# Value patterns of 128 rows for the first two heads, and three activation tables loaded by one-element activations

**Profile.** The page is one execution under the profiler, slowest core; times in us unless marked ns, Lnnn a source line. Parts: engine busy times, 40 slices in busy tenths (PEclk is TensorE's granted clock), DMA queues, the critical chain, the costliest instruction groups (busy, mean ns, idle before and its releaser), DMA issues. The chain is left out here.

```text
span 651.2 us, 11301 instructions; the slowest of 8 cores (639.4 to 651.2 us)
## 1 busy us (share of the span) xinstructions
PE 540.9 (83%) x4178; PEld 319.0 (49%) x4178; DVE 463.6 (71%) x886; ACT 304.3 (47%) x706; POOL 261.8 (40%) x291
## 2 busy tenths in 40 slices
PE   6899898899998888895477769999998477889993
PEld 4534444454454445562233336788644211257883
DVE  7445899999999993756999994678352899623211
ACT  4450492761670001617555650632224599964540
POOL 5874799989767640204666650111300000000000
PEclk9755899999999998998699999999759755598997
DMA  6000300000000001930000000000160000000000
GB/s 147 13 1 13 132 14 14 2 13 14 2 14 14 1 2 44 270 102 1 0 1 1 1 1 1 2 0 1 33 228 1 0 1 1 1 1 0 1 1 12
DMA packets 10872, 17.86 MB, mean 27 GB/s; under 512 B 4321, under 2 KB 9410, under 8 KB 10050
## 3 DMA queue, kind: packets, MB, share of 16 engines
q1 hardware_dynamic: 10818, 17.15, 9.3%
HBM read 15.45 MB, written 0.19 MB: 24 GB/s over the span
## 5 line engine op out<-in xcount | busy, mean ns | idle before, releaser
L794 POOL TENSOR_TENSOR phz_driven<-phz_u,phz_drive 128x736 f32<-128x736 f32 x64 | 103.3, 1620 | 29.6 <-PE ps L583 25.1
L599 PE MATMUL ps<-phz_back,ident 64*64 64x184 f32 x1024 | 57.0, 338 | 15.1 <-DVE phz_z L953 14.7
L583 PE MATMUL ps<-phz_driven,ident 64*64 64x184 f32 x1024 | 60.4, 351 | 6.4 <-POOL phz_driven L794 4.1
L914 DVE TENSOR_TENSOR_SCAN ps<-phz_decays,ps 128x400 f32<-128x400 f32 x64 | 63.7, 995 | 2.6
L571 PE MATMUL ps<-phz_v_rows,phz_lane_pick 32*128 32x367 f32 x128 | 62.4, 578 | 1.4 <-DVE phz_u L911 1.3
L1353 POOL TENSOR_TENSOR ssm_h<-ssm_u,ssm_b_lane 128x734 f32<-128x734 f32 x31 | 50.6, 1634 | 25.8 <-DVE ssm_hc L1420 19.8
L928 DVE TENSOR_TENSOR phz_back<-ps,phz_turn 128x736 f32<-128x736 f32 x64 | 59.1, 924 | 2.2
L2020 PE MATMUL ps<-wave_wav,wave_pick 128*32 128x367 f32 x256 | 41.2, 790 | 21.2 <-ACT wave_wav L2045 21.2
L583 PEld LDWEIGHTS ps<-phz_driven,ident 64*64 64x64 f32 x1024 | 35.2, 139 | 44.4 <-issue 22.7
L196 ACT ACTIVATE phz_prod<-phz_turn,phz_starts 128x46 f32<-128x46 f32 x224 | 52.0, 333 | 9.3 <-POOL phz_turn L133 9.3
L1431 DVE TENSOR_TENSOR_SCAN ssm_h<-ps,ssm_h 128x734 f32<-128x734 f32 x32 | 53.6, 1678 | 0.8 <-POOL ssm_h L1353 0.8
(11 more groups left out here) (436 smaller groups left out, 999.6 us busy)
## 6 DMA issues: line engine op xcount, KB each, us to landing
moe_w<-in_moe_w SPq DMA_DIRECT2D x4, 2048.0 KB
moe_w<-in_moe_w SPq DMA_DIRECT2D x2, 1024.0 KB, 6.1
phz_drive<-phz_drive SPq DMA_DIRECT2D x16, 92.0 KB, 2.3
phz_wk<-in_wk_w SPq DMA_DIRECT2D x1, 512.0 KB
phz_wq<-in_wq_w SPq DMA_DIRECT2D x1, 512.0 KB
moe_gamma<-in_moe_gamma SPq DMA_DIRECT2D x1, 512.0 KB
moe_b<-in_moe_b SPq DMA_DIRECT2D x1, 512.0 KB
tok_w<-in_tok_kernel SPq DMA_DIRECT2D x1, 256.0 KB, 3.4
```

The source lines that it names most:

```text
L583: ins = nc.tensor.matmul(rows_of_blocks()[to * HALF:(to + 1) * HALF, x, :, :, TERMS:].rearrange("p a k c -> p k a c"), g.ident[rows, rows] ...
L599: ins = nc.tensor.matmul(out[to * HALF:(to + 1) * HALF, :].rearrange("p (a c) -> p a c", c=SPAN), g.ident[rows, rows], back[n % 2][rows, x ...
L794: nc.gpsimd.tensor_tensor(driven[n % 2][:, :, :, :], u[h % 2][:, :, c * SPAN:(c + 1) * SPAN].unsqueeze(1).broadcast_to(shape), g.drive_tab ...
L914: nc.vector.tensor_tensor_scan(g.ps[:, STATE_BANK, 0:2 * SCANNED], decays[n // SPANS % 2][:, :, :, :].rearrange("p t k c -> p (t k c)"), b ...
```

**Old kernel.**

| | us |
|---|---|
| median of 3 runs | 650.27 (649.23 to 650.57) |
| the profiled execution | 653.06 |
| its slowest core's span (core 2) | 651.2 |
| its fastest core's span (core 5) | 639.4 |

**Computes.**

```python
# first attention: 8 heads of width 32; v = x @ wv.T + b, split in heads
kv = jnp.einsum('blhi,blhj->blhij', k, v)
conv = ifft(fft(filt) * fft(kv))[:, :length]          # a decaying, turning sum over the frames
conv_with_past = conv + last[:, None] * prog[None] * ph[None, None]
out_h = jnp.einsum('blhi,blhij->blhj', q, conv_with_past.real)
# first ffn: 16 experts, each takes its top frames
affinity = softmax(einsum('bsd,de->bse', x, gate_weight)).transpose(0, 2, 1)
h = gelu(einsum('bekd,edh->bekh', x_in, w1) + b1)
# second ffn: top two of 8 experts, a layer norm on each expert's output
y = _layernorm(xf + h, gamma[e], beta[e])             # with a square root
# third ffn: sine and cosine of 64 phases from each of the 128 channels
sin_theta, cos_theta = _lookup_sin_cos(x[..., None, :] / wavelength + B_param)
```

**Change tried.** The patterns for heads 0 and 1 (`head_pick`) now have all 128 rows, zero outside the head's own 32 rows, so the matmuls of these two heads (16 of them, each of two records in the trace) contract over 128 rows of `v_rows` and not over 32. VectorE lays these two patterns, and ScalarE lays the old `lane_pick`, for the heads 2 to 7, at step 1. In three places ScalarE gets a one-element activation ahead: a gelu after the exponential of the first ffn, a square root after that of the second (only where it has the norms), and a sine ahead of the layer of sines.

```diff
@@ -217,7 +217,6 @@
         w2 = s.sb("w2", [DIM, TAPS // 2 + 1, DIM])
         bias = s.sb("bias", [DIM, 1])
         scale, v, vn, th = (s.sb(n, [DIM, FRAMES]) for n in ("scale", "v", "vn", "th"))
-        own_row = s.sb("own_row", [DIM, WIDTH])
         re_im, last = (s.sb(n, [DIM, 2, LANE_TILES]) for n in ("re_im", "last"))
         mag2, inv, t0 = (s.sb(n, [DIM, LANE_TILES]) for n in ("mag2", "inv", "t0"))
         norm = LayerNorm(nc, g, s, g.hidden, g.normed)
@@ -369,8 +368,9 @@
             tt(v[:, :], v[:, :], th[:, :], ALU.mult).then_inc(y_ready, 1)
 
             dve.wait_ge(cleared, 4)
-            done(nc.vector.tensor_reduce(own_row[:, :], g.ident[:, :].rearrange("p (h j) -> p j h", j=WIDTH), AX_X, ALU.add))
-            lay_on_lanes(nc.vector.tensor_copy, g.lane_pick, own_row)
+            nc.vector.tensor_reduce(g.own_row[:, :], g.ident[:, :].rearrange("p (h j) -> p j h", j=WIDTH), AX_X, ALU.add)
+            for k in range(2):
+                lay_on_lanes(nc.vector.tensor_copy, g.head_pick[k], g.ident[:, k * WIDTH:(k + 1) * WIDTH])
             norm.vector(dve)
         g.chapter.last_added = norm.ready
 
@@ -508,11 +508,12 @@
         v_rows = [s.sb(f"v_rows{group}", [DIM, FRAMES]) for group in range(2)]
         near_same = s.sb("near_same", [DIM, 2, FRAMES])
         near_last = s.sb("near_last", [DIM, 2, ODD])
-        (pads_set, k_filled, k_read, q_filled, q_read, rows_filled, rows_read, late_rows_read, v_filled, u_done, drive_done, decay_ready,
+        (pads_set, k_filled, k_read, q_filled, q_read, rows_filled, rows_read, late_rows_read, picks_laid, v_filled, u_done, drive_done, decay_ready,
          scanned, carry_step, turned, z_ready, q_done, summed, out_copied, projected, table_step,
          levels_ready, odd_made, odd_ready, drives_made, added, paired, near_step,
          same_done, same_summed, same_out, last_summed, last_out, drives_ready, crossed_even, crossed_odd) = (s.sem(n) for n in (
-             "pads_set", "k_filled", "k_read", "q_filled", "q_read", "rows_filled", "rows_read", "late_rows_read", "v_filled", "u_done", "drive_done",
+             "pads_set", "k_filled", "k_read", "q_filled", "q_read", "rows_filled", "rows_read", "late_rows_read", "picks_laid",
+             "v_filled", "u_done", "drive_done",
              "decay_ready", "scanned", "carry_step", "turned", "z_ready", "q_done", "summed", "out_copied", "projected",
              "table_step", "levels_ready", "odd_made", "odd_ready", "drives_made", "added", "paired",
              "near_step", "same_done", "same_summed", "same_out", "last_summed", "last_out",
@@ -564,11 +565,14 @@
             def fill_v(n):
                 h, t = divmod(n, TILES)
                 group, k = divmod(h, HEAD_GROUP)
-                rows = slice(k * WIDTH, (k + 1) * WIDTH)
                 if t == 0:
                     pe.wait_ge(rows_ready[group], 1)
+                    if h == 2:
+                        pe.wait_ge(picks_laid, 1)
+                rows = slice(k * WIDTH, (k + 1) * WIDTH) if h > 1 else slice(0, DIM)
+                pick = (g.lane_pick if h > 1 else g.head_pick[k])[rows, t, :]
                 wait_from(pe, u_done, n - 1 if n < TILES else n)
-                nc.tensor.matmul(g.ps[:, v_bank(n), 0:FRAMES], g.lane_pick[rows, t, :], v_rows[group][rows, :],
+                nc.tensor.matmul(g.ps[:, v_bank(n), 0:FRAMES], pick, v_rows[group][rows, :],
                                  start=True, stop=True).then_inc(v_filled, 1)
 
             def add_blocks(n):
@@ -756,6 +760,8 @@
             for n in range(steps):
                 h, c = divmod(n, SPANS)
                 pair, at = divmod(n, 2 * SPANS)
+                if n == 1:
+                    lay_on_lanes(nc.scalar.copy, g.lane_pick, g.own_row).then_inc(picks_laid, 1)
                 if c == 1 and 1 <= h < HEADS - 1:
                     spread_decay(h + 1)
                 if c == 1 and h + 2 < HEADS:
@@ -1048,6 +1054,7 @@
         probs = s.sb("probs", [DIM, CHUNKS, experts])
         aff_t, left = (s.sb(n, [96, FRAMES]) for n in ("aff_t", "left"))
         best8 = s.sb("best8", [96, 8])
+        gelu_first = s.sb("gelu_first", [DIM, 1])
         gate_parts, aff_parts, aff_mid = (s.sb(n, [96, FRAMES], BF16) for n in ("gate_parts", "aff_parts", "aff_mid"))
         aff_rest, gates = s.sb("aff_rest", [96, FRAMES]), s.sb("gates", [experts, FRAMES])
         hid = s.sb("hid", [DIM, experts, FRAMES])
@@ -1124,6 +1131,7 @@
             norm.scalar(act)
             act.wait_ge(shifted, 1)
             nc.scalar.activation(probs[:, :, :], probs[:, :, :], ACT.Exp).then_inc(exps_ready, 1)
+            nc.scalar.activation(gelu_first[:, :], g.eps5[:, :], ACT.Gelu_apprx_tanh)
             act.wait_ge(turned, 1)
             nc.scalar.copy(left[:, :], g.ps[0:96, TURN_BANK, 0:FRAMES]).then_inc(left_ready, 1)
             for e in range(experts):
@@ -1576,6 +1584,8 @@
                                ).then_inc(rows_copied, 1)
             act.wait_ge(gap_ready, 1)
             nc.scalar.activation(e2[:, :], m2[:, :], ACT.Exp).then_inc(exp_ready, 1)
+            if with_norm:
+                nc.scalar.activation(g.root_first[:, :], g.eps6[:, :], ACT.Sqrt)
             for e in range(1, experts):
                 read_up(e)
                 if e == 2:
@@ -1982,7 +1992,7 @@
         s = Stage(nc, ctx, "wave", g.chapter)
         w_t, b_t = s.sb("w_t", [DIM, waves]), s.sb("b_t", [DIM, waves])
         half_pi = s.sb("half_pi", [DIM, 1])
-        silu_first = s.sb("silu_first", [DIM, 1])
+        silu_first, sin_first = s.sb("silu_first", [DIM, 1]), s.sb("sin_first", [DIM, 1])
         idx = [s.sb(f"idx{p}", [DIM, four + direct, EVEN], I32) for p in range(IDX_RING)]
         fold = [s.sb(f"fold{p}", [DIM, folded, EVEN]) for p in range(FOLD_RING)]
         wav = [s.sb(f"wav{p}", [DIM, 2 * four, EVEN]) for p in range(WAV_RING)]
@@ -2033,6 +2043,7 @@
         def _(act):
             norm.scalar(act)
             act.wait_ge(prep, 1)
+            nc.scalar.activation(sin_first[:, :], half_pi[:, :], ACT.Sin)
             for b in range(batches):
                 act.wait_ge(index_ready, b + 1)
                 wait_from(act, used, b - WAV_RING + 1)
@@ -2265,7 +2276,9 @@
             g.kbias, g.qbias = sb1("phz_kb", [DIM, HEADS]), sb1("phz_qb", [DIM, HEADS])
             g.obias, g.wout = sb1("phz_ob", [DIM, 1]), sb1("phz_wout", [DIM, 2, DIM])
             g.row_pick = sb1("phz_row_pick", [DIM, 2 * DIM - PER_TILE])
+            g.own_row = sb1("phz_own_row", [DIM, WIDTH])
             g.lane_pick = sb1("phz_lane_pick", [DIM, TILES, DIM])
+            g.head_pick = [sb1(f"phz_head_pick{k}", [DIM, TILES, DIM]) for k in range(2)]
             column_rows = g.d["wout_w"].rearrange("(h c j) k f -> c h j k f", h=HEAD_GROUP, c=4)
             column_rows = [column_rows[column] for column in range(4)]
             half = DIM // 2
```

**After the run.** New time over old: 0.9803, so faster.

The changed kernel takes 638.52 us, median of 10 runs; the kernel before took 650.93 us beside it. The ratio is 0.9803 with a 95% interval of 0.979 to 0.9816. The profiled execution took 638.08 us; its slowest core is core 0 with 636.2 us, and the spans of the eight lie between 630.2 and 636.2 us.

What follows compares the result with a forecast made beforehand. The prediction took the head of the first attention to wait for TensorE at half clock. From 650.3 us it took 11 for the clock and 1.3 for the sine, and added 0.5 for the root: 638.5 us, range 633 to 647.

Steps and rivals of the forecast that it cites:

- The main cause: First attention: 16 early fills of 128 rows count as more work, keeping TensorE's clock up or restoring it soon; saves 11 us.
- made of narrow products alone: First attention: the low-clock stretch consists of 32-row fills and 64 x 64 products; no separate size.
- the 128-row query product: First attention, slowest core: the low clock ended only after a step with this product; no separate size.
- The size of that step, 11 us: Head of first attention: 10 to 12 us from five steps, about 3 from eight fills, 3 lost to a clock drop.
- the first five steps: First attention: 27.2 us falls to 15 to 17 us at 3.0 to 3.7 us each, saving 10 to 12 us.
- the eight fills ahead of them: Before the first attention's first five steps: 128-row fills save about 3 us more.
- One fall of the clock: Wait for the first key and query products: the clock may drop once, put at 3 us lost.
- The sine's load: Ahead of the layer of sines: the sine table leaves the path, saving 1.3 us.
- The gelu's load: First ffn: the early gelu table gives nothing, as VectorE's search for the top frames lasts longer.
- The root's load: Second ffn: the load moves from beside the statistics to delay the second expert's activations, plus 0.5 us.
- The patterns fit where they were put: VectorE's extra patterns fit its 1.35 us wait ahead of the norm; ScalarE's copies fit into a wait.

**Why the prediction was right, and which of its steps missed.**

**The main cause: the clock of TensorE follows the rows here.** The prediction was that TensorE sat at half clock early in the first attention because its products used 32 of the array's rows, and that the early fills (the products that spread the value rows over the lanes) would hold the clock up if they had 128. That is what the 12.4 us (650.9 to 638.5) are, for the larger part: with every other part of the change kept and the fills cut back to 32 rows the kernel took 647.7 us, so the rows bring about 9 us. With 64 rows it took 641.3 us, and with 128 rows for the first head alone 643.1 us. Time at half clock between 26 and 74 us was 29.9 us a core in the kernel before, 30.5 with 32 rows, 16.1 with 128 rows for the first head alone, 11.7 with 64 rows and 2.1 with 128 (means of eight cores). The sixth scan, the first one after the five slow steps, started at a median of 66.9 us before, 64.5 with 32 rows and 55.8 with 128. The added rows have weights of zero: they change nothing in the sum and take no time of their own. A 32-row fill at full clock took 0.88 us for its two records in the kernel before, and a 128-row one takes 0.88 us after. The Trainium skill, "TensorE: Matmul & The Clock Gate", section "Why this matters for your kernels", says that a single product over 32 rows takes as long as one over 128; the traces agree. The same section advises keeping TensorE busy without a break to have the clock released, and here the traces part from it. On the slowest core of the kernel before, TensorE was busy in all of the 12 us from 54 to 66 and stayed at half clock:

```profile
54.00:58.00 4.00, 4.00 (x16) 1.77 (x20) 0.54 (x1) 0.57 (x1) 0.00 (x0) 0.50 0.00 0
58.00:62.00 4.00, 4.00 (x38) 2.14 (x34) 3.12 (x5) 0.00 (x0) 3.29 (x3) 0.50 0.00 0
62.00:66.00 4.00, 4.00 (x31) 2.10 (x24) 3.09 (x5) 0.00 (x0) 1.78 (x2) 0.50 0.29 61
```

With the fills cut back to 32 rows it was busy 94% of the time from 42 to 66 us on the slowest core and stayed at half clock too.

**What the rows do not explain.** The stretch at half clock wasn't made of narrow products alone, as the prediction read it: on that core it also held four key and query products of 128 rows. Fills of 32 rows don't bring the clock down wherever they stand: on the same core of the kernel before, the steps from 74 to 240 us, with one such fill each, ran at a granted clock of 1.00. Nor was the 128-row query product needed for the rise, as the prediction had it: on the slowest core of the kernel with its fills cut back to 32 rows, the clock was up from 65.8 us on and that product came at 66.3. What brings the clock back up wasn't tried, nor whether more products in place of more rows would hold it.

**The size of that step, 11 us, was nearly right, by errors that offset each other.** The prediction took 10 to 12 us from the first five steps and 3 us from the eight fills ahead of them, and gave 3 back for one fall of the clock. The steps gave less. From the first scan to the sixth the slowest core went from 27.2 to 21.5 us, which is 5.7 us; a core that had no fall at all needed 19.6 us, not the 15 to 17 forecast. The two steps that have two fills took 4.9 and 5.5 us, not 3.7, even at full clock. TensorE's timeline on a core without a fall (core 5 of the kernel after), in the second of the two:

```profile
43.27 0.89 PE L575 MATMUL ps<-phz_v_rows,phz_head_pick 128*128 128x367 f32 x2
45.93 0.89 PE L575 MATMUL ps<-phz_v_rows,phz_head_pick 128*128 128x367 f32 x2 [1.78 <-DVE phz_u L917]
46.65 0.78 PE L553 MATMUL ps<-normed,phz_wk 128*128 128x367 f32 x2
47.36 0.89 PE L587 MATMUL ps<-phz_driven,ident 64*64 64x184 f32 x16
48.07 0.81 PE L603 MATMUL ps<-phz_back,ident 64*64 64x184 f32 x16
48.80 0.89 PE L575 MATMUL ps<-phz_v_rows,phz_head_pick 128*128 128x367 f32 x2
```

TensorE waited 1.78 us for VectorE's product to free the bank before the second fill; the two fills are a chain of fill and product, not work laid beside the scan, and the clock can't shorten VectorE's part of it. In the other direction, the stretch from the first fill to the first scan shrank by 4.2 us on the slowest core, from 13.9 to 9.8: the eight fills gave 2.2 us (8.3 to 6.1, where 3 were forecast), and the key and query products between them and the first step, which also ran at full clock, gave 2.0 us that the prediction had no term for. The falls cost the slowest core 1.9 us (21.5 against 19.6), not 3. Scans and start together give 9.4 us on the slowest core (its sixth scan went from 68.7 to 59.3 us), where the prediction said 11. By the medians of the eight cores they give 10.5 us, but 2.2 us of that is a first fill that began at 25.8 us and not at 28.1, ahead of any product that was changed; each is one execution, and its cores scatter by 4 us there.

**One fall of the clock, in the wait for the first key and query products: not there.** No core's clock fell in that wait: all eight needed 9.8 us from their first fill to their first scan. Between 26 and 74 us four cores had no time at half clock and the others 0.7 to 6.9 us; three cores had their falls later, within the steps, one of them twice. The slowest core, 636.2 us, is this one, with 6.9 us; the four with none ended at 630.2 to 631.3 us.

**The sine's load: right, 1.3 us forecast, and it brought more.** Ahead of the indices it lies in a wait of 5.5 us. Taking only that one-element activation out again gave 640.7 us, 2.1 us more than with it: 1.4 us in the stretch that ends in the first sine (about 53.5 to 54.9 us), and, on six of eight cores, about 1.5 us in the window attention, a later stage, whose products fell to half clock (422 ns each, against 275). That second part wasn't foreseen. In the kernel before all eight cores had this fall, in the kernel after none. It follows the clock's timing and not the sine's load alone: with only the square root's one-element activation taken out, three of eight cores had it. The Trainium skill, "ScalarE: Activation LUTs", section "What ACT_TABLE_LOAD costs", gives 1283 ns for a load and about 1380 ns of drain with it, 2.66 us in all. The trace has 1.28 us for the load, the next activation follows within 0.02 us, and taking a load off the path gave 1.4 us: here only the load was paid for.

**The gelu's load: missed.** The prediction gave it nothing, since VectorE's search for the top frames lasts longer than the sixteen gelus. It does, but the gate products come after the sixteen up products in TensorE's program, and those are paced by the gelus. The kernel before and the kernel after, core 0, TensorE and VectorE:

```profile
270.88 0.54 DVE L1168 SCALAR_TENSOR_TENSOR moe_gate_parts<-moe_left,moe_aff_parts 96x367 bf16<-96x367 f32 x1
...
272.53 0.48 PE L1103 MATMUL ps<-moe_gate_parts,moe_pick_bf 96*128 96x367 bf16 x2
```

```profile
261.43 0.54 DVE L1176 SCALAR_TENSOR_TENSOR moe_gate_parts<-moe_left,moe_aff_parts 96x367 bf16<-96x367 f32 x1
...
262.02 0.48 PE L1110 MATMUL ps<-moe_gate_parts,moe_pick_bf 96*128 96x367 bf16 x2 [0.20 <-DVE moe_gate_parts L1176]
```

The gates were ready at 271.42 and their first product began at 272.53, held 1.1 us by the last up products; after the change it begins 0.05 us after the gates. From its exponential to its sum the stage went from 25.8 to 24.8 us on all eight cores, and back to 25.8 with the three one-element activations taken out.

**The root's load: right in sign, 0.5 us forecast, 0.8 us measured.** The stretch of the second ffn went from 48.6 to 49.4 us on all cores, and back to 48.6 with the root's activation taken out. The third expert's up products wait for a bank that ScalarE frees late: TensorE idles 0.54 us there, and those products begin 3.38 us after the ones ahead of them, not 2.68. TensorE on core 0 of the kernel after, then on core 0 with the root's activation taken out:

```profile
403.31 2.84 PE L1526 MATMUL ps<-moe_w,moe_hid 128*128 128x128 f32 x24
406.69 2.73 PE L1516 MATMUL ps<-normed,moe_w 128*128 128x367 f32 x8 [0.54 <-ACT moe_hid L1571]
```

```profile
400.05 2.84 PE L1526 MATMUL ps<-moe_w,moe_hid 128*128 128x128 f32 x24
402.73 2.63 PE L1516 MATMUL ps<-normed,moe_w 128*128 128x367 f32 x8
```

Without it the kernel took 637.0 us, against 638.5, with an interval too wide to call the total. Seven of eight cores were then also 1.3 us or more faster in the full attention that follows, but with all three activations taken out only one core was, so that part isn't shown to be the root's.

**The patterns fit where they were put.** VectorE ended its six copies at 22.18 us and the squares it waits for next came at 22.25 on the slowest core, so they just fit. ScalarE laid the third pattern at step 1, in a wait.

**What to carry to other kernels.**

Where a trace shows TensorE busy and its granted clock at 0.50, look at how many rows the products use: a small one can be given all 128 rows with zeros in the weights, for no time of its own, and the whole stretch may then run at the other level. Try it and look: 32-row fills also ran at full clock, in later steps of the same kernel. A load of ScalarE's table is worth what it holds up behind it: ask not only which engine is done last but which products stand in TensorE's program behind those that the activation feeds, and put the load in a wait that no other activation needs. And look for the clock behind the change too: moving one load in one stage took away a fall of the clock, 1.5 us, in a later one, and taking out another brought it back on some cores.

**What the runs showed of the hardware that was not expected.**

- Rows with weights of zero count for the clock: 96 of the 128 rows of each pattern are zero outside the head's own, and the clock held.
- The number of rows acted by degrees: on the mean of eight cores, 30.5, 11.7 and 2.1 us were at half clock with 32, 64 and 128 rows, though with 64 rows the cores lay anywhere from 4.4 to 27 us.
- The fall in the window attention came at the same place of the program on all eight cores of the kernel before, although their clocks had fallen and risen at different times in the first attention, and on none of the kernel after. It goes with when the clock rose at the end of the sines. In the kernel before that was 4.2 to 4.7 us ahead of the silu, in the kernel after 6.1 to 6.8 us ahead. Without the sine's or without the root's activation, the cores with a rise 4.0 to 4.7 us ahead had the fall, and those with one 3.8 to 4.0 or 6.7 to 7.2 us ahead had none (3.99 us without a fall, 4.04 with one). Why the cores agree so closely wasn't tried and stays open.
